# A six-stage perceiver kernel: one block over a fixed memory map, and softmax sums inverted and spread through DMA

**Profile.** How to read it: one execution, slowest core, us unless ns; L and a number is a source line. 1 busy time by engine, 2 the same in 40 slices (tenths; PEclk the granted TensorE clock), 3 DMA queues, 4 the chain that set the end, 5 groups by cost and what they waited for, 6 DMA issues and landing times. The chain is left out here.

```text
span 853.8 us, 12182 instructions; the slowest of 8 cores (837.9 to 853.8 us)
## 1 busy us (share of the span) xinstructions
PE 796.8 (93%) x4458; PEld 625.1 (73%) x4458; DVE 579.3 (68%) x1112; ACT 409.8 (48%) x721; POOL 227.8 (27%) x238
## 2 busy tenths in 40 slices
PE   7998999999999999999999999999845989989997
PEld 6667888888888788888788788876642546667744
DVE  6577689779969989979989977775632533324312
ACT  3456556556755775755765655653110422210321
POOL 2553343233334343333434323420320100000000
PEclk9887888889999999999999999999986999997887
DMA  8300100010010010010010010000599086769800
GB/s 262 117 8 0 50 1 2 1 49 1 2 50 1 1 50 1 1 50 1 1 50 2 1 30 21 1 1 1 150 287 281 6 233 221 240 202 291 292 1 3
DMA packets 43483, 63.23 MB, mean 74 GB/s; under 512 B 2248, under 2 KB 35480, under 8 KB 43296
## 3 DMA queue, kind: packets, MB, share of 16 engines
q1 hardware_dynamic: 43424, 62.46, 23.9%
HBM read 62.38 MB, written 0.07 MB: 73 GB/s over the span
## 5 line engine op out<-in xcount | busy, mean ns | idle before, releaser
L421 POOL TENSOR_TENSOR keys<-kcos,ksin 128x512 f32<-128x512 f32 x128 | 167.7, 1310 | 334.6 <-DVE ksin L583 334.6
L492 ACT ACTIVATE p_hi<-clipped 128x512 fp32r<-128x512 f32 x128 | 81.3, 635 | 198.4 <-DVE clipped L592 198.4
L778 PEld LDWEIGHTS ps<-qblk,keys 128*128 128x128 f32 x1024 | 137.2, 198 | 19.2 <-issue 7.0
L778 PE MATMUL ps<-qblk,keys 128*128 128x128 f32 x1024 | 142.6, 284 | 1.5 <-POOL keys L421 1.2
L592 DVE TENSOR_SCALAR clipped<-ps 128x512 f32<-128x512 f32 x128 | 87.3, 682 | 52.3 <-PE ps L778 51.9
L207 PE MATMUL ps<-zT_hi,wk_hi 128*128 128x512 f32 x256 | 115.7, 452 | 0.6 <-DVE kcos L581 0.4
L207 PE MATMUL ps<-p_hi,z_hi 128*128 128x512 f32 x256 | 105.5, 412 | 6.6 <-ACT mix L504 3.5
L208 PE MATMUL ps<-p_lo,z_hi 128*128 128x512 f32 x256 | 104.0, 406 | 0.0
L209 PE MATMUL ps<-p_hi,z_lo 128*128 128x512 f32 x256 | 103.8, 405 | 0.0
L209 PE MATMUL ps<-zT_hi,wk_lo 128*128 128x512 f32 x256 | 103.4, 404 | 0.0
L208 PE MATMUL ps<-zT_lo,wk_hi 128*128 128x512 f32 x256 | 103.3, 404 | 0.0
(11 more groups left out here) (333 smaller groups left out, 1037.8 us busy)
## 6 DMA issues: line engine op xcount, KB each, us to landing
room<-in_ctx SPq DMA_DIRECT2D x11, 1024.0 KB, 5.4
x_rawT<-in_ctx_T SPq DMA_DIRECT2D x8, 1024.0 KB, 8.8
up_a<-in_L_ffn_w SPq DMA_DIRECT2D x8, 512.0 KB, 10.9
down_a<-in_L_ffn_w SPq DMA_DIRECT2D x8, 512.0 KB, 13.1
x_raw<-in_ctx SPq DMA_DIRECT2D x4, 1024.0 KB, 7.3
up_a<-in_L_ffn_W SPq DMA_DIRECT2D x3, 1024.0 KB, 16.9
down_a<-in_L_ffn_W SPq DMA_DIRECT2D x3, 1024.0 KB, 16.3
up_c<-in_L_ffn_W SPq DMA_DIRECT2D x3, 1024.0 KB, 15.9
```

The lines of the kernel that those rows point to most:

```text
L421: nc.gpsimd.tensor_tensor(out=keys[u % 2][:, t % HALF, (t // HALF) * HS:(t // HALF + 1) * HS], in0=kcos[t % 2][:], in1=ksin[t % 2][:], op= ...
L492: nc.scalar.activation(p_hi[n % NH][:], clipped[n % 2][:], ACT.Exp, scale=DH ** -0.5)
L778: last = nc.tensor.matmul(score_ps[t % 2][:, j * P:(j + 1) * P], keys[u % 2][:, j, t * P:(t + 1) * P], qblk[u % 2][:, j].rearrange("p a n ...
```

**Timings so far.**

| what | value |
|---|---|
| profiled execution / span | 855.5 / 853.8 us |
| TensorE (PE) busy | 796.8 us, 93% |
| VectorE (DVE) busy | 579.3 us, 68% |
| ScalarE (ACT) busy | 409.8 us, 48% |
| GpSimd (POOL) busy | 227.8 us, 27% |
| first cross-attention | about 0 to 605 us |
| self-attention | 605 to 630 us |
| first experts | 651 to 681 us |
| second cross-attention | 682 to 776 us |
| spiral, second experts | 778 to 802, 802 to 854 us |

**Task.**

```
x = x + L0_xattn(layernorm(x), ctx)     # x (8, 64, 256), ctx (8, 1024, 256); 16 heads of 64, rope on keys:
      q = ln(lat) @ Wq;  k, v = split(ln(ctx) @ Wkv);  k = rope(k)
      attn = softmax(clip(q @ k.T * 64**-0.5, -11, 11));  out = (attn @ v) @ Wo + bo
x = x + L0_attn(layernorm(x))           # windowed causal self-attention, 16 heads of 16, gated
x = x + L0_ffn(layernorm(x))            # 8 experts 256-512-256, top 2, layer norms
x = x + L1_xattn(layernorm(x), ctx, ctx)# 16 heads of 16 over the same 1024 context tokens
x = x + L1_attn(layernorm(x))           # spiral convolution over the batch, then an MLP 256-1024-256
x = x + L1_ffn(layernorm(x))            # 8 experts 256-1024-256, top 2, plus a shared expert
```

**Patch.** All stages now share one block. Buffers are placed by hand at fixed SBUF addresses, each stage's in regions whose former contents are dead, and semaphores are reused with an offset; where a block end ordered two stages, a semaphore now does. SyncE runs one list of loads for the whole kernel: the first experts' weights and three of the eight contexts go into regions of the first cross-attention as they fall free. The second cross-attention has four places for contexts (rows and columns) in place of two. In the first cross-attention, 15 of 16 units no longer spread and invert their sums on TensorE and VectorE: a DMA gathers the row of 512 sums into a 128x4 tile, VectorE inverts it, a DMA stores it in DRAM and two DMAs spread it from there. The last unit keeps the old way. In the prologue the two norms of the latents are one (variance times 1 + eps plus eps squared), and the 36 and 6 dummy matmuls are gone.

```diff
-        with ExitStack() as rest:
-            own_tokens_buffers(rest, sb, sem, c)
-            for stage in (self_attention_0, experts_0, cross_attention_1, spiral_1, experts_1):
...
-                with ExitStack() as own:
-                    stage(own, nc, A, sb, sem, c)
+    sizes = {"weights": 65536, "q": 16384, "room": 8192, "wo": 8192, "keys0": 16384, "keys1": 16384, "z1": 16384, "wv": 8192,
+             "p": 16384, "mix": 16384, "outT": 8192, "sa_rows": 3136}
...
+        def spread_sums(u):
+            sp.wait_ge(mix_copied, KT * u + 1)
+            row = mix[0:1, 0, (u // 2) % 2, 8 * (u % 2):8 * (u % 2) + 8, :]
+            sp.dma_start(sums[:], row.rearrange("p h (q c) -> p (h q) c", c=4)).then_inc(den_gathered, 16)
+            sp.wait_ge(den_inverted, u + 1)
+            sp.dma_start(sums_d.rearrange("j a (q c) -> (j a q) c", c=4), sums[:]).then_inc(den_stored, 16)
+            sp.wait_ge(den_stored, 16 * (u + 1))
+            if u >= 4:
+                sp.wait_ge(out_mm, u // 4)
+            for a in range(2):
+                sp.dma_start(rden[64 * a:64 * a + 64, (u % 2) * HALF:(u % 2) * HALF + HALF, (u // 2) % 2, :],
+                             sums_d[:, a, :].unsqueeze(0).to_broadcast([64, HALF, N])).then_inc(rden_spread, 16)
+
+        load_context(1)
+        for u in range(UNITS):
+            if u > 0:
+                spread_sums(u - 1)
+            if u % 2 == 0 and u // 2 + 2 < B:
+                load_context(u // 2 + 2)
...
-                    if u > 0 and t in (4, 5):
-                        reciprocals(u - 1, t - 4)
+                if u > 0 and t == 4:
+                    invert_sums(u - 1)
...
+        def invert_sums(u):
+            dve.wait_ge(den_gathered, 16 * (u + 1))
+            nc.vector.reciprocal(sums[:], sums[:]).then_inc(den_inverted, 1)
...
-                        if t == 3:
-                            sum_probabilities(u - 1)
...
-            keep_clock(nc, mix_ps[0], ident, 36)
...
+        nc.vector.tensor_scalar(lat_work.var[:], lat_work.mv[:, :, 1], 1.0 + EPS, EPS * EPS, ALU.mult, ALU.add).then_inc(lat_work.var_ready, 1)
...
-            keep_clock(nc, mix_ps[0], ident, 6)
...
+    def sync(sp):
+        front.sync(sp)
...
+        load(sp, c.sa_wproj, "L0_attn_Wproj", c.sa_loaded)
+        sp.wait_ge(front.mix_mm, 2 * (B - 1) * ST)
+        for e in (0, 1):
+            load_expert0(sp, e)
+        sp.wait_ge(front.key_mm, 2 * B * ST)
+        for e in (2, 3):
+            load_expert0(sp, e)
...
+        sp.wait_ge(front.key_ready, 2 * B * ST)
+        for e in range(4, E):
+            load_expert0(sp, e)
+        sp.wait_ge(front.qblk_ready, 2 * B)
+        load_context(sp, 0)
+        sp.wait_ge(front.score_mm, 2 * B * ST)
+        load_context(sp, 1)
+        sp.wait_ge(front.mix_mm, 2 * B * ST)
+        load_context(sp, 2)
...
+        sp.wait_ge(*attention.proj_mm(1))
+        load_context(sp, 3)
+        sp.wait_ge(*experts0.down_mm(E // 2))
+        load(sp, c.spiral_w1[:], "L1_attn_w1", c.spiral_w_loaded)
+        load(sp, c.spiral_w2[:], "L1_attn_w2", c.spiral_w_loaded)
+        load_expert1(sp, 0)
+        for b in range(4, B):
+            sp.wait_ge(*cross.mix_mm(b - 3))
+            load_context(sp, b)
+        for e in (1, 2):
+            load_expert1(sp, e)
+        for e in range(3, 7):
+            sp.wait_ge(*cross.mix_mm(e + 2))
+            load_expert1(sp, e)
+        sp.wait_ge(*spiral.down_mm(1))
+        load_expert1(sp, 7)
```

More of the change, by code:

```diff
@@ L11 @@
-from contextlib import ExitStack
 import numpy as np
@@ L75, in link, with __init__, __call__, open @@
         self.eng.wait_ge(self.sem, self.n)
+class Signal:
+    def __init__(self, sem, base):
+        self.sem, self.base, self.up = sem, base, (sem, 1)
+    def __call__(self, n):
+        return self.sem, self.base + n
+class Signals:
+    def __init__(self, alloc):
+        self.alloc, self.sems, self.count = alloc, {}, {}
+    def open(self, name, incs):
+        if name not in self.sems:
+            self.sems[name], self.count[name] = self.alloc(name), 0
+        signal = Signal(self.sems[name], self.count[name])
+        self.count[name] += incs
+        return signal
@@ L141, with __init__, take @@
-class NormWork:
[L144 to L148, removed]
+class Region:
+    def __init__(self, nc, start, size):
+        self.nc, self.at, self.end = nc, start, start + size
+    def take(self, name, shape, dt=F32):
+        size = int(np.prod(shape[1:])) * 4
+        assert self.at + size <= self.end, (name, self.at + size - self.end)
+        tensor = self.nc.alloc_sbuf_tensor_at(name, shape, dt, offset=self.at)
+        self.at += -(-size // 32) * 32
+        return tensor
@@ new lines, with memory, region @@
+SBUF_FROM, SBUF_TO = 16512, 229344
+def memory(nc):
+    m, at = Shared(), SBUF_FROM
+    def region(size):
+        nonlocal at
+        at += size
+        assert at <= SBUF_TO, at - SBUF_TO
+        return at - size
+    sizes = {"weights": 65536, "q": 16384, "room": 8192, "wo": 8192, "keys0": 16384, "keys1": 16384, "z1": 16384, "wv": 8192,
+             "p": 16384, "mix": 16384, "outT": 8192, "sa_rows": 3136}
+    m.start = {name: region(size) for name, size in sizes.items()}
+    m.sizes = sizes
+    m.small = Region(nc, at, SBUF_TO - at)
+    m.of = lambda name, skip=0, size=None: Region(nc, m.start[name] + skip, size or sizes[name] - skip)
+    return m
@@ L263, in cross_attention_0 @@
     HS = S // 2
[L264 to L285, removed]
     NH = 3
@@ L300, in cross_attention_0 @@
[L300 to L304, removed]
+    mem, small = c.mem, c.mem.small
+    weights, p_place, outs = mem.of("weights"), mem.of("p"), mem.of("outT")
+    z0 = [weights.take(f"z0_{n}", [P, ST, D], F32R) for n in ("hi", "lo")]
@@ new lines, in cross_attention_0 @@
+    wk_hi = weights.take("wk_hi", [P, KT, H * DH], F32R)
+    wk_lo = weights.take("wk_lo", [P, KT, H * DH], F32R)
+    zT = [weights.take(f"zT_{n}", [P, KT, S], F32R) for n in ("hi", "lo")]
+    cosT = weights.take("cosT", [P, S])
+    sinT = weights.take("sinT", [P, S])
+    ksin = [weights.take(f"ksin{i}", [P, HS]) for i in range(2)]
+    kcos = [weights.take(f"kcos{i}", [P, HS]) for i in range(2)]
+    z1_place = mem.of("z1")
+    z1 = [z1_place.take(f"z1_{n}", [P, ST, D], F32R) for n in ("hi", "lo")]
@@ new lines, in cross_attention_0 @@
+    z_hi, z_lo = [z0[0], z1[0]], [z0[1], z1[1]]
+    q = mem.of("q").take("q", [P, NPAIR, B, N])
+    keys = [mem.of(f"keys{i}").take(f"keys{i}", [P, HALF, S]) for i in range(2)]
+    wv = mem.of("wv").take("wv", [P, KT, H * DH])
+    wo = mem.of("wo").take("wo", [P, NPAIR, D])
+    clipped = [p_place.take(f"clipped{i}", [P, M]) for i in range(2)]
+    p_hi = [p_place.take(f"p_hi{i}", [P, M], F32R) for i in range(NH)]
+    p_lo = [p_place.take(f"p_lo{i}", [P, M], F32R) for i in range(NH)]
+    mix = mem.of("mix").take("mix", [P, KT, 2, H, N])
@@ new lines, in cross_attention_0 @@
+    outT = outs.take("outT", [P, NPAIR, P])
+    qblk = [outs.take(f"qblk{i}", [P, HALF, 2, N]) for i in range(2)]
+    first_row = outT[0:1].rearrange("p j r -> p (j r)")
+    raw = c.room[:].rearrange("p (t d) -> p t d", t=ST)
+    bo = small.take("bo", [P, D])
+    pair_mask = small.take("pair_mask", [P, 2])
+    wq, wk = (keys[1][:].rearrange("p a s -> p (a s)")[:, i * KT * H * DH:(i + 1) * KT * H * DH].rearrange("p (k n) -> p k n", k=KT)
+              for i in range(2))
+    kbias, kbias_swap, vbias = (small.take(n, [P, NPAIR]) for n in ("kbias", "kbias_swap", "vbias"))
@@ new lines, in cross_attention_0 @@
+    rden = outT[:].rearrange("p j (a n) -> p j a n", a=2)
+    ones = small.take("ones", [P, P])
+    sums = small.take("sums", [P, 4])
+    sums_d = nc.dram_tensor("sums_spread", (HALF, 2, N), F32).ap()
+    lat = mix[:, 0].rearrange("p a h n -> p (a h n)")[:, 0:TT * D].rearrange("p (t d) -> p t d", t=TT)
+    latT = mix[:, 1].rearrange("p a h n -> p (a h n)")[:, 0:KT * T].rearrange("p (k t) -> p k t", k=KT)
+    lat_work = NormWork(small, sem, "lat", TT)
+    ctx_work = NormWork(small, sem, "ctx", ST)
@@ new lines, in gpsimd, with context_root, queries, add_key @@
+    def gpsimd(pool, step, beside):
+        step.link(nc.gpsimd.memset(c.half[:], -0.5))
+        step.link(nc.gpsimd.memset(ident[:], 0.0))
+        step.link(nc.gpsimd.affine_select(out=ident[:], in_=ident[:], compare_op=ALU.not_equal, fill=1.0,
+                                          base=0, pattern=[[-1, P]], channel_multiplier=1))
+        step.link(nc.gpsimd.memset(ones[:], 1.0))
+        pool.sem_inc(consts_made, 1)
+        for i in range(2):
+            nc.gpsimd.memset(z_hi[i][:, :, 0:1].bitcast(F32), 1.0)
+            nc.gpsimd.memset(z_lo[i][:, :, 0:1].bitcast(F32), 0.0)
+        norm_root(nc, pool, lat_work, c.half, 1)
+        def context_root(b):
+            pool.wait_ge(ctx_work.var_ready, b + 1)
+            nc.gpsimd.tensor_tensor(out=ctx_work.rstd[:], in0=ctx_work.var[:], in1=c.half[:], op=ALU.pow).then_inc(ctx_work.rstd_ready, 1)
```

(165 more changed lines are left out.)

2622 lines of the change are left out of this document (1259 added, 1363 removed).

**Predicted.** TensorE, busy 530.74 of 540 us from 60 to 600 us, was taken as the bound, then dependences and block ends. Savings of 10 + 20.5 + 4 + 6 - 1 = about 39.5 us gave 820 or 813, stated as 817 us, range 804 to 832.

**Outcome.** The kernel now needs 7.9% less time.

The new kernel took 785.23 us (median), the kernel before 855.46 us in runs beside it: a ratio of 0.921, 95% interval 0.918 to 0.924.

What follows compares the result with a forecast made beforehand.

Steps and rivals of the forecast that it cites:

- the sum: Total saving forecast over the whole kernel: 10 + 20.5 + 4 + 6 - 1 = about 39.5 us.
- worth little: First cross-attention: removing VectorE's 27 us of reciprocals gains little, since VectorE is busy only 452 of 540 us.
- The sums: First cross-attention: fifteen units lose the small matmuls spreading softmax sums, 0.65 us each, saving 10 us of TensorE.
- The DMA round trip that replaces the sums' work: First cross-attention: it runs beside steps of about 4 us and has several to land; counted as nothing.
- The other outcome that was forecast: First cross-attention: late gather and spread DMAs stall VectorE some 3 us a unit, 45 us in all; about 862 us.
- The block end after self-attention: VectorE and TensorE idle until SyncE has issued all expert loads; one block with those loads moved earlier saves 20.5 us.
- The cause that was named beside it: End of self-attention: one block with the expert loads moved into the last units takes all of the 20.5 us.
- The second cross-attention: TensorE waits 5.0 us for context columns and 2.8 us for rows; four buffers, three filled early, save 6 us.
- 2.8 us of its waits: Second cross-attention: TensorE's wait taken as one for rows of the context, part of the waits from which 6 us come.
- The other block ends and the dummy matmuls behind them: Remaining block ends give 1.9 us and about 1 us more, dummy matmuls behind them 1 us; counted as 4.
- The prologue with one norm and no warming matmuls: Prologue: the shorter norm gains nothing as keys wait for sinT; first real matmuls may run at lower clock, 1 us lost.
- The clock: No gain counted for granted clock; only 1 us lost if the first real matmuls run at the lower clock without warming.

**Why the prediction was wrong in size, and what took the 70 us.**

The forecast was 817 us, with 804 as its lower bound; the new kernel took 785.2. The change took 70 us where the sum had 39.5. Two steps of the sum failed. The larger is the granted clock of the old kernel, which the sum put at nothing: 21 to 25 us. The smaller is the work taken off VectorE, called "worth little": 7 to 10 us.

The main cause of the gain is work and waits taken off the path, worth 46 us on cores at full clock (mean granted clock of at least 0.98: about 818 us before, 772.4 after): about 19 for the softmax sums, about 19 for the block end after self-attention, 7 for the second cross-attention, and a small remainder. The rest of the 70 us, some 24, comes with the granted clock and with cores that waited longer than the undisturbed ones. In the profiled executions the first cross-attention ended 37 us earlier, of which 20 are the work and 17 the clock; the second experts took 4 us less by the median core and 7.6 less on the slowest, by the clock alone; the second cross-attention with its end took 11 us less by the median core, where the undisturbed one shows 7 for it and 2 to 3 for its end.

- **The sums, forecast 10 us, measured 17 to 20.** This is the smaller of the two failed steps. The forecast said that TensorE's 0.65 us a unit come off because TensorE is busy 98% of the stage, and that VectorE's 27 us "are worth little, as it is busy 452 of 540 us". TensorE's part was right: with its small matmuls put back alone the new kernel's undisturbed cores rose from 772.4 to 781.2 us. VectorE's was not: with the reciprocals alone put back they rose to 782.3 us, with both to 789.1. The undisturbed old kernel takes 20 us longer over the same stage; about 3 of them were not traced, and the waits between the engines, which were not put back, are a candidate. Time added on either engine lengthens the loop, by 9 / 15 = 0.6 and 10 / 15 = 0.7 us a unit, and the two add up. That the operations stand in a chain of steps that crosses both engines is the reading that fits this; the chain itself was not traced. The share of busy time doesn't show it. On undisturbed cores, 60 to 560 us, before (without dummies), then after:

```profile
60.00:560.00 500.00, 491.53 (x2835) 410.14 (x2834) 434.98 (x727) 316.81 (x551) 181.89 (x143) 1.00 0.05 16
```

```profile
60.00:560.00 500.00, 493.91 (x2895) 422.62 (x2894) 419.86 (x728) 324.14 (x564) 188.97 (x196) 0.99 0.07 19
```

TensorE is as busy in both, yet after the change it gets through 2,895 matmuls in the window in place of 2,835, and VectorE is 15 us less busy.

- **The DMA round trip that replaces the sums' work, forecast nothing, right.** The gather, the small reciprocal, the store and the spread leave one wait of 2.69 us, behind the last unit that uses them. The other outcome that was forecast, VectorE stalled by 3 us a unit because the DMAs land late, did not come.
- **The block end after self-attention, forecast 20.5 us, right.** VectorE and TensorE idled until SyncE had issued its last load (in the profiled execution 0.4 us before they started). With one block they idle 0.0 us there; on an undisturbed core of the old kernel, the kernel before without its dummies, the idle was 18.50 us:

```profile
632.46 0.43 DVE L163 BATCH_NORM_STATS2 e_stats<-xo 128x6 f32<-128x256 f32 x1 [18.50 <-PEq L1080]
```

  The cause that was named beside it was too wide: the loads moved early are not needed for this. With every expert load held until the first cross-attention was done, the experts still started without idle time. Behind the idle time the clock was low as well: on one old core TensorE had 0.64 in the first 22 us of the experts, and three old cores took 37 us for them, against 29.1 to 32.4 on the new ones. That the pause brings this is not shown: with the loads held back and no pause, one core of eight took 35.6 us at 0.81.
- **The second cross-attention, forecast 6 us, measured 7.** It took 88.6 us before on an undisturbed core and 81.9 after; the waits for context columns are gone. By the median of all eight cores, with the wait at its end, it was 93.3 before and 82.3 after, so on most cores this term was larger than the 7. The forecast took 2.8 us of its waits as one for context rows, a wait for which the profile names no releaser. The early loads carry this term: with them held back and all four places for contexts kept, TensorE waited 3.4 to 6.0 us for a weight on seven of eight cores, its granted clock was 0.69 behind that wait on one of them, and the stage took 85.3 to 91.9 us in place of 82.3 to 82.6.
- **The other block ends and the dummy matmuls behind them, forecast 4 us, measured 2 to 3.** The 1.94 us ahead of the spiral are gone.
- **The prologue with one norm and no warming matmuls, forecast 1 us lost, about right.** The first mix is copied at 99.4 us after and 99.2 before at full clock. With the old prologue put back the undisturbed cores took 770.8 us against 772.4.
- **The clock, forecast nothing, 21 to 25 us.** This is the larger failed step. The sum was taken off a time of the old kernel that had low stretches inside, and gave nothing for their going away. The old kernel's window of 60 to 600 us already read 0.95, and the page's row of the clock had eights at its start and near its end. On the chip of the first profile every core ran at 0.81 from 24 to 184 us, and the slowest one again in the last experts, which took 51.4 us there against 43.7 at full clock. The first stretch costs 16 to 19 us: with both parts of the sums and the old prologue put back into the new kernel, cores with the stretch took 804 to 806 us in the profiled execution and cores without it about 790; in the old kernel without its dummy matmuls, cores with it ended the first cross-attention at 607 us and cores without it at 587 to 589. In the new kernel most cores had no such stretch.

What sets the low clock is not settled. The dummy matmuls alone don't: put back into the new kernel, they left 36 of 48 core records at 0.98 or more. In the old kernel they may take part: on one chip 12 of 40 core records had 0.97 or more without them, and none of 56 with them. The sums alone and the old prologue alone don't bring it to the new kernel either (28 of 32 and 30 of 40 at 0.98 or more). Together they brought the old stretch to one pair of cores in each of five runs and to others in some. Chips differ too: the old kernel had no undisturbed core record of 56 on one, and 12 and 10 of 56 on two others. What in the rest of the old kernel brings the stretch to all eight cores at once was not tried.

The sum can be checked on undisturbed cores: 818 before, less 789.8 with the sums' work and the prologue put back, leaves 28 us, and the block ends and the second cross-attention are 18.5 + 2.5 + 7 = 28.

**What to carry to other kernels.**

A loop whose TensorE is 98% busy by the profile can still gain from work taken off VectorE: ask what one iteration of the loop takes, not how full each engine is, and try it by putting the work of one engine back alone. The end of a block waits until the queue engine has issued everything in it, so look at when its last load was issued beside when the next stage began, and read the granted clock behind the pause as well. And read the granted clock of each stretch and core before the sum: take the part that is work from cores at full clock, and forecast the rest apart, with a range of its own.

**What the runs showed of the hardware that was not expected.**

- **A third value of the clock, in pairs of cores.** Stretches at 0.81 of about 160 us were traced on cores 0 and 1, on 4 and 5 and on 6 and 7 together, with others at 1.00 in the same work; in other executions the mean clocks of 2 and 3 fell together. In the new kernel with the dummy matmuls back, cores 4 and 5 had one from 74 to 234 us and took 793.0 and 791.2 us, the others 771.2 to 772.5.
- **A low clock cost the loop less than its ratio.** At 0.81 a matmul of 128x512 is recorded with 434 ns in place of 391 to 399, and one of 128x128 with 309 in place of 278, 9 to 11% more. These records overlap, so the loop is the better measure: the first two units after the first copy of the mix took 71.4 us at 0.81 and 63.0 at full clock in the new kernel with the sums' work and the old prologue back (13% more), and 69.7 against 60.6 with the dummy matmuls alone back (15%). 1 / 0.81 would be 23%.
- **Issuing a DMA can be long.** SyncE took 2.29 us for an expert's weight and, in the new kernel, 7.15 us for the issue of one context's columns with many transfers still under way (that they held it up is inferred). In one block this is off the path; at a block's end it was on it.
- **Reciprocals by size.** 0.94 us for 128x128 on VectorE, 0.12 to 0.17 us for 128x4; the detour by DMA buys 0.8 us of VectorE for each half of a unit and hides its own time.
